# A two-layer transformer block on eight cores: feed-forward product as 268 + 268 columns, all row-maximum masks in VectorE's maximum instruction, new order of work

## The chip, the cores and the metric

One Trainium2 chip with eight cores runs the same program on each core. Four batch rows are shared by eight cores, two cores a row, and no core talks to another. A core has TensorE (matmuls, PE in the profile, with its weight loads as PEld), VectorE (DVE), ScalarE (ACT), GpSimd (POOL) and SyncE (SP), which issues the DMAs. The metric is the device time of the slowest core in microseconds (us).

## What is computed

The reference applies four residual steps to x of shape (4, 512, 512): attention with a block-sparse mask that for 512 tokens is simply causal, a feed-forward step, causal attention with other weights, and the same feed-forward step again.

```python
x = x + attn_a(layernorm(x))    # 32 heads of 16, 8 key heads, rotary, causal softmax
x = x + ffn(layernorm(x))
x = x + attn_b(layernorm(x))
x = x + ffn(layernorm(x))

def ffn(x):
    result = x @ W_base.T + b_base                       # 512 columns
    ax = x @ A_w.T                                       # 16 columns
    probs = softmax(x @ router_w.T)                      # 8 columns
    mixed = einsum('bseq,bse->bsq', einsum('bsr,erq->bseq', ax, cores), probs)
    return result + (mixed @ B_w.T) * 2
```

All of it is float32. The weights enter in two parts (hi and lo) that together keep float32's accuracy, so each product of 512 rows takes 12 matmuls for a tile: four pieces of x_hi with w_hi, four with w_lo, four of x_lo with w_hi.

## The kernel before

**Tiles.** A core computes the first layer for all 512 tokens of its batch row (tiles n = 0 to 3 of 128 tokens) and the second layer for its own half (tiles 4 and 5). Keys and values of the second layer are computed for all four tiles (steps xP, KV, KT2). Attention runs in halves hf = 0, 1 of four key heads.

**A tile's way.** xT transposes the normalised rows, QKV multiplies, rope and head split follow (VectorE, GpSimd, ScalarE; the activations that write `qslot` and `kslot` are the split's first part, VectorE's subtractions on the same tiles its second), QT transposes the heads. `nat` computes scores in natural form, only to find each row's maximum (VectorE, `row_max`). The maxima of a half are transposed (MT, the matmul with `rowmax`), scaled on ScalarE and stored by two DMAs as an additional row of QT. S are the scores in transposed form, ScalarE's exponential writes `probs`, PV multiplies by the values, `ctx`, CT and cT bring the context back, O is the dense product.

**Row maxima.** A bank of PSUM holds 512 columns. As long as two heads' keys fit (`two_in_bank`: tiles 0, 1 and 4), a unit is a pair of heads: one matmul for both, then one matmul with `sel_sb` and `neg_sb` (or `neg_own_sb`) that adds the causal mask, and one reduction on VectorE over both. Otherwise (tiles 2, 3, 5) a unit is one head, without a mask matmul, and VectorE's maximum instruction (`tensor_tensor_reduce`, shown as CUSTOM_DVE_ANT_0, followed by a read of the accumulator) adds the mask `seen` while it reduces. There are 48 pair units and 96 single ones.

**Feed-forward.** `wf` holds 512 columns of W_base and then 24 of A_w and router_w. Step F24 multiplies the 24 columns (12 matmuls) into a bank of its own. The router (VectorE copies them, `f24`, and takes the maximum, ScalarE takes the exponential, VectorE mixes, TensorE transposes u, ScalarE copies uT) runs beside step F, which multiplies the 512 columns (12 matmuls). Step L adds uT times `lora_sb`, and VectorE adds the bank to the rows (`residual`). Tiles 4 and 5 end the program.

**Order.** The order of steps on each engine is written out as strings of letters (ORDER); each letter is the next step of its kind. Units use four PSUM banks (`work`) in turn in TensorE's order. A unit that is drained late on VectorE or ScalarE stops TensorE at the fourth unit after it. Weights come in chunks through two staging places: SP issues the load (W), ScalarE writes the high part (H), VectorE (first four chunks) or GpSimd writes the low part, and only then is the place free.

## Time and profile before

| | us |
|---|---|
| median of 3 runs | 237.05 (236.91 to 237.28) |
| the profiled execution | 236.28 |
| its span, slowest core (core 1) | 234.5 |
| spans of the eight cores | 230.9 to 234.5 |
| busy: TensorE / its weight loads | 219.9 / 155.4 |
| busy: VectorE / ScalarE / GpSimd | 158.5 / 141.5 / 72.5 |
| granted TensorE clock, mean of the core | 0.985 |

A row of a timeline gives the start in us from the span's start, the length, engine, line, operation, what it writes and reads, and how many instructions are merged; in brackets the engine's idle time before it and what ended it. Matmuls overlap, so what one costs on a busy TensorE is the distance between two starts, not its length. Lines are those of the kernel before. `stage` is the weights' staging place.

### The profile page before, as it was taken

How to read it: one execution, taken by the hardware profiler on the slowest of the kernel's cores; microseconds unless marked ns; L12 is line 12 of the kernel's file. 1: busy time of each engine (PE TensorE's matmuls, PEld its weight loads, DVE VectorE, ACT ScalarE, POOL GpSimd, SP SyncE). 2: the span in 40 equal slices, each digit the busy share in tenths (PEclk: the TensorE clock that was granted, in tenths of full speed). 3: DMA queues.
4: the chain of work that ended last, by engine and by line, in shares of the span. 5: the costliest groups of instructions: out<-in, count | busy, mean ns of one | idle time of the engine just before them, and what ended most of it. 6: DMA issues, size and time to landing. Idle time of an engine off the chain costs nothing.

```text
span 234.5 us, 3991 instructions; the slowest of 8 cores (230.9 to 234.5 us)
## 1 busy us (share of the span) xinstructions
PE 219.9 (94%) x1362; PEld 155.4 (66%) x1362; DVE 158.5 (68%) x470; ACT 141.5 (60%) x299; POOL 72.5 (31%) x88
## 2 busy tenths in 40 slices
PE   7559989999999999999999999999999999999983
PEld 5359777874666755567577568887785664756861
DVE  1176994998979899689455606565979998334531
ACT  2550579578775486967926394446569856775130
POOL 3732492349230250510372511333340700000040
PEclk9967999999999999999999999999999999999999
DMA  5986200000510001220022100000000000000002
GB/s 102 310 214 170 90 5 4 3 1 1 191 67 4 0 11 60 67 68 4 0 98 85 46 0 3 0 22 0 27 1 3 3 1 0 4 0 1 0 3 89
DMA packets 7252, 10.32 MB, mean 44 GB/s; under 512 B 2144, under 2 KB 3760, under 8 KB 7232
## 3 DMA queue, kind: packets, MB, share of 16 engines
q1 hardware_dynamic: 7232, 10.06, 14.6%
q8 instruction: 11, 0.18, 0.3%
q14 instruction: 9, 0.07, 0.1%
HBM read 8.91 MB, written 0.52 MB: 40 GB/s over the span
## 4 chain that ended last, share of the span: by engine, by line
PE 77%; DVE 10%; DMA 6%; ACT 3%; SPq 2%; issue 1%; POOL 1%; ACTq 0%
PE scores L894 11%; PE ctx_ps L913 10%; PE work L810 10%; PE work L812 10%; PE work L816 9%; PE work L793 9%; PE work L863 9%; PE scores L899 4%; DMA x_sb<-in_x 3%; DVE rowmax L1110 3%; PE work L995 2%; DMA stage<-in_wf 2%; DVE work L1106 2%; ACT xn L615 1%; DVE stats L1029 1%
## 5 line engine op out<-in xcount | busy, mean ns | idle before, releaser
L685 ACT ACTIVATE probs<-scores 128x512 f32<-128x512 f32 (+1 forms) x128 | 65.9, 572 | 25.1 <-PE scores L894 14.4
L894 PE MATMUL scores<-QT,KT 128*128 128x512 f32 (+1 forms) x128 | 46.4, 427 | 0.2 <-ACT probs L685 0.2
L863 PE MATMUL work<-KT,QT 128*128 128x384 f32 (+11 forms) x144 | 43.0, 383 | 0.9 <-ACT KT L664 0.7
L1106 DVE CUSTOM_DVE_ANT_0 work<-work,seen_sb 128x288 f32<-128x288 f32 (+7 forms) x64 | 34.9, 605 | 4.2 <-PE work L863 3.8
L863 PEld LDWEIGHTS work<-KT,QT 128*128 128x128 f32 x144 | 25.1, 191 | 9.0 <-issue 2.2
L913 PE MATMUL ctx_ps<-probs,V 128*32 128x512 f32 (+1 forms) x256 | 29.9, 574 | 0.0
L542 POOL TENSOR_TENSOR rot<-qk,sin_sb 128x160 f32<-128x160 f32 (+1 forms) x24 | 13.9, 598 | 46.1 <-DVE qk L1052 32.7
L894 PEld LDWEIGHTS scores<-QT,KT 128*128 128x128 f32 x128 | 23.4, 190 | 5.6 <-ACT probs L685 2.4
L523 POOL TENSOR_TENSOR rstd<-veps,neghalf 128x1 f32<-128x1 f32 x14 | 8.5, 605 | 60.2 <-DVE veps L1031 60.2
L810 PE MATMUL work<-w_hi,xT_hi 128*128 128x384 f32 (+1 forms) x64 | 21.2, 347 | 0.3 <-ACT xT_hi L621 0.2
L1110 DVE TENSOR_REDUCE rowmax<-work 128x2 f32<-128x128 f32 (+7 forms) x48 | 19.9, 463 | 1.3 <-PE work L872 0.9
L812 PE MATMUL work<-w_lo,xT_hi 128*128 128x384 f32 (+1 forms) x64 | 19.7, 325 | 0.0
L1106 DVE CUSTOM_DVE_ANT_0 work<-work,seen_own_sb 128x320 f32<-128x320 f32 (+3 forms) x32 | 17.9, 624 | 0.0
L810 PE MATMUL work<-wf_hi,fT_hi 128*128 128x24 f32 (+1 forms) x48 | 15.2, 329 | 0.0
L812 PE MATMUL work<-wf_lo,fT_hi 128*128 128x24 f32 (+1 forms) x48 | 15.1, 327 | 0.0
L607 ACT ACTIVATE QT<-work 128x512 fp32r<-128x512 f32 x24 | 13.1, 599 | 3.1 <-PE work L793 2.7
L793 PE MATMUL work<-ident_sb,xn 128*128 128x128 f32 x56 | 8.9, 288 | 6.3 <-ACT xn L615 6.0
L566 POOL TENSOR_TENSOR w_lo<-stage,w_hi 128x768 fp32r<-128x768 f32 x4 | 7.4, 1850 | 23.0 <-ACT w_hi L632 23.0
L810 PEld LDWEIGHTS work<-w_hi,xT_hi 128*128 128x128 f32 x64 | 13.1, 204 | 2.1 <-issue 1.6
L1029 DVE BATCH_NORM_STATS2 stats<-x_sb 128x6 f32<-128x512 f32 x12 | 8.3, 690 | 8.7 <-DMA x_sb<-in_x 8.6
L615 ACT ACTIVATE xn<-x_sb,offset,rstd 128x512 f32<-128x512 f32 x12 | 9.6, 815 | 7.2 <-DVE offset L1037 7.1
L913 PEld LDWEIGHTS ctx_ps<-probs,V 128*32 128x32 f32 x256 | 6.0, 108 | 11.6 <-issue 6.2
(116 smaller groups left out, 442.5 us busy)
## 6 DMA issues: line engine op xcount, KB each, us to landing
stage<-in_w SPq DMA_DIRECT2D x6, 384.0 KB, 3.1
stage<-in_wd SPq DMA_DIRECT2D x4, 512.0 KB, 6.7
stage<-in_wf SPq DMA_DIRECT2D x2, 536.0 KB, 5.3
x_sb<-in_x SPq DMA_DIRECT2D x4, 256.0 KB, 6.3
probs<-in_w SPq DMA_DIRECT2D x2, 384.0 KB, 7.1
x_own<-x_sb SPq DMA_DIRECT2D x4, 128.0 KB, 2.5
out_x<-x_own SPq DMA_DIRECT2D x2, 256.0 KB, 2.1
b_sb<-in_b SPq DMA_DIRECT2D x1, 384.0 KB, 8.4
```

The costliest lines, as they stand in the source:

```text
L542: ins = nc.gpsimd.tensor_tensor(dst[:, :, e, :], src[:, :, 1 - e, :], tab[:, e, :].unsqueeze(1).to_broadcast([P, heads, HALF]), ALU.mult)
L607: nc.scalar.activation(dst, src, ACT.Copy, scale=scale).then_inc(work_drained[BANK_OF[unit]], 1)
L685: nc.scalar.activation(probs[:, s % RING, lo:hi], scores[:, s % SCORE_BANKS, lo:hi], ACT.Exp).then_inc(exp_done, 1)
L793: ins = nc.tensor.transpose(dst[:, k * P:(k + 1) * P], piece, ident[:])
L810: nc.tensor.matmul(dst, turned[0][:, k, columns], weights[0][:, k, first:first + width], start=(opens and k == pieces[0]), stop=False)
L812: nc.tensor.matmul(dst, turned[0][:, k, columns], weights[1][:, k, first:first + width], start=False, stop=False)
L816: ins = nc.tensor.matmul(dst, turned[1][:, k, columns], weights[0][:, k, first:first + width], start=False, stop=(closes and k == pieces[-1]))
L863: ins = nc.tensor.matmul(bank(unit)[:, 0:len(gs) * keys], QT[:, n % QRING, q, j * P:(j + 1) * P], KT[:, layer, gs[0]:gs[-1] + 1, 0:keys], ...
L894: ins = nc.tensor.matmul(scores[:, s % SCORE_BANKS, lo:hi], KT[:, layer, g, i * P:(i + 1) * P], QT[:, n % QRING, g // 2, lo:hi], start=Tru ...
L913: ins = nc.tensor.matmul(ctx_ps[VW * c:VW * (c + 1), lo:hi], V[:, layer, i, GH * hf + c, :], probs[:, (s + c) % RING, lo:hi], start=(i == ...
L1106: drained(nc.vector.tensor_tensor_reduce(bank(unit)[:, 0:keys], bank(unit)[:, 0:keys], seen[:, BANK - keys:BANK], 1.0, MASKED, ALU.add, AL ...
L1110: drained(nc.vector.tensor_reduce(rowmax[:, hf, e:e + len(gs), gs[0] % GH // 2, j], bank(unit)[:, 0:len(gs) * keys].rearrange("p (g k) -> ...
```

## The change

Three edits and a new order.

1. The 24 small columns move to the front of `wf`. Step F24 now multiplies the first 268 columns (24 small ones and the left 244 of W_base), step F the other 268. F's bank holds 268 columns of product; L writes two matmuls, one that adds to these 268 and one that writes the LoRA part of the left 244 columns into the bank's rest. VectorE adds the left 244 columns from F24's bank within the router step (F24's bank stays in use until then), and after L two sums, of 244 and 268 columns.
2. Pair units have no mask matmul. VectorE takes each head of the pair with its own maximum instruction. The three tables of the mask matmuls and their loads go; the two warming matmuls ahead of a few maxima read other tables.
3. All five ORDER strings are new.

```diff
@@ ORDER (one of five strings) @@
     "gpsimd": spelled("gpsimd",
-        "aaddddaaeeddIdIeeIdpIIpIIIqqpAqADDdpdAqADdDdIIppqq"),
+        "aaddaddaddIdIeedpeeIqIpqIIpIIAAqDdpqADdADdDdIIpqpq"),
@@ block.sync @@
-            sp.dma_start(sel_sb[:], sel).then_inc(masks_loaded, 16)
-            sp.dma_start(neg_sb[:], neg).then_inc(masks_loaded, 16)
...
-            sp.dma_start(neg_own_sb[:], neg_own).then_inc(layer2_loaded, 16)
@@ natural (TensorE) @@
-                for unit in units:
-                    if len(unit[4]) == 1:
-                        continue
-                    count = len(unit[4])
-                    dst = bank(unit)[:, 0:count * keys].rearrange("q (g k) -> q g k", g=count)
-                    close_unit(nc.tensor.matmul(dst[:, :, keys - diagonal:keys], sel_sb[:], minus[:, 0:count, :],
-                                                start=False, stop=True), unit)
+                    close_unit(nc.tensor.matmul(bank(unit)[:, 0:len(gs) * keys], QT[:, n % QRING, q, j * P:(j + 1) * P],
+                                                KT[:, layer, gs[0]:gs[-1] + 1, 0:keys], start=True, stop=True), unit)
@@ feed-forward (TensorE) @@
-                    product(step, (fT_hi, fT_lo), tile_columns(n), (wf_hi, wf_lo), HID, FFN_SMALL, ("fT", n))
+                    product(step, (fT_hi, fT_lo), tile_columns(n), (wf_hi, wf_lo), 0, FFN_HALF, ("fT", n))
...
-                    product(step, (fT_hi, fT_lo), tile_columns(n), (wf_hi, wf_lo), 0, HID, ("fT", n), closes=False)
+                    product(step, (fT_hi, fT_lo), tile_columns(n), (wf_hi, wf_lo), FFN_HALF, FFN_HALF, ("fT", n), closes=False)
...
-                    close_unit(nc.tensor.matmul(bank(("F", n)), uT[:, n % 2, :], lora_sb[:], start=False, stop=True), ("F", n))
+                    nc.tensor.matmul(bank(("F", n))[:, 0:FFN_HALF], uT[:, n % 2, :], lora_sb[:, FFN_LEFT:HID], start=False, stop=True)
+                    close_unit(nc.tensor.matmul(bank(("F", n))[:, FFN_HALF:BANK], uT[:, n % 2, :], lora_sb[:, 0:FFN_LEFT],
+                                                start=True, stop=True), ("F", n))
@@ row_max (VectorE) @@
-                drained(nc.vector.tensor_reduce(
-                    rowmax[:, hf, e:e + len(gs), gs[0] % GH // 2, j],
-                    bank(unit)[:, 0:len(gs) * keys].rearrange("p (g k) -> p g k", g=len(gs)), AX_X, ALU.max), unit)
+                for place, g in enumerate(gs):
+                    columns = bank(unit)[:, place * keys:(place + 1) * keys]
+                    ins = nc.vector.tensor_tensor_reduce(columns, columns, seen[:, BANK - keys:BANK], 1.0, MASKED, ALU.add, ALU.max,
+                                                         rowmax[:, hf, g % 2, g % GH // 2, j:j + 1])
+                drained(ins, unit)
@@ residual and router (VectorE) @@
+            def residual_turned(n):
+                unit = ("F", n)
+
+                wait_drained(dve, work_drained, ("F24", n))
+                wait_filled(dve, work_filled, unit)
+                left, right = rows_of(n)[:, 0:FFN_LEFT], rows_of(n)[:, FFN_LEFT:HID]
+                nc.vector.tensor_tensor(left, bank(unit)[:, FFN_HALF:BANK], left, ALU.add)
+                drained(nc.vector.tensor_tensor(right, bank(unit)[:, 0:FFN_HALF], right, ALU.add), unit)
...
-                drained(nc.vector.tensor_copy(f24[:, n % 2, :], bank(unit)[:, 0:FFN_SMALL]), unit)
-
-                wait_drained(dve, work_drained, unit)
+                wait_mark(mark(nc.vector.tensor_copy(f24[:, n % 2, :], bank(unit)[:, 0:FFN_SMALL])))
                 nc.vector.tensor_reduce(negmx[:], f24[:, n % 2, RANK:FFN_SMALL], AX_X, ALU.max,
                                         negate=True).then_inc(negmx_ready, 1)
+                left = rows_of(n)[:, 0:FFN_LEFT]
+
+                dve.wait_ge(bias_added[1], n + 1)
+                drained(nc.vector.tensor_tensor(left, bank(unit)[:, FFN_SMALL:FFN_HALF], left, ALU.add), unit)
```

**ScalarE at the start of the program.** `w_hi` are the first four weight chunks, `wd_hi` the two halves of the dense weights, `qslot` and `kslot` the first part of the head split. Before:

```order
L632 ACTIVATE w_hi<-stage 128x2x384 x2
L615 ACTIVATE xn<-x_sb,offset,rstd 128x512
L621 ACTIVATE xT_hi<-work 128x4x128
L632 ACTIVATE w_hi<-probs 128x2x384 x2
L711 ACTIVATE ident_r<-ident_sb 128x128
L638 ACTIVATE qslot<-roped 128x32x16
L643 ACTIVATE kslot<-roped 128x4x32
```

After:

```order
L628 ACTIVATE w_hi<-stage 128x2x384
L611 ACTIVATE xn<-x_sb,offset,rstd 128x512
L628 ACTIVATE w_hi<-stage 128x2x384
L628 ACTIVATE w_hi<-probs 128x2x384 x2
L617 ACTIVATE xT_hi<-work 128x4x128
L628 ACTIVATE wd_hi<-stage 128x1024 x2
L707 ACTIVATE ident_r<-ident_sb 128x128
L634 ACTIVATE qslot<-roped 128x32x16
L639 ACTIVATE kslot<-roped 128x4x32
```

Both `wd_hi` activations now stand ahead of the first head split; before, the first came after the transposed maxima of tile 0 and the second within tile 1's scores.

**VectorE at the last maxima of tile 1**, between the head split of tile 2 (`qslot`, `kslot`) and the maxima of tile 2 (288 columns). Before:

```order
L1072 TENSOR_TENSOR qslot<-roped,qslot 128x16x16
L1075 TENSOR_TENSOR kslot<-roped,kslot 128x4x16
L1110 TENSOR_REDUCE rowmax<-work 128x2 x2
L1106 ISA work,rowmax<-work,seen_sb 128x288
L1106 ISA rowmax 128x1
```

After:

```order
L1059 TENSOR_TENSOR qslot<-roped,qslot 128x16x16
L1062 TENSOR_TENSOR kslot<-roped,kslot 128x4x16
L1093 ISA work,rowmax<-work,seen_sb 128x256
L1093 ISA rowmax 128x1
L1093 ISA work,rowmax<-work,seen_sb 128x256
L1093 ISA rowmax 128x1
```

The two reductions (two units of two heads) have become four maximum instructions, each with its accumulator read; the first two of the four are shown, and tile 2's maxima follow as before.

**TensorE at the end of the program**, where tile 5's dense product (`wd`) meets tile 4's feed-forward products (`wf`); `ctxn` is the transpose ahead of the dense product. Before:

```order
L810 MATMUL work<-wf_hi,fT_hi 128x24
L812 MATMUL work<-wf_lo,fT_hi 128x24
L816 MATMUL work<-wf_hi,fT_lo 128x24 x4
L793 MATMUL work<-ident_sb,ctxn 128x128 x2
L810 MATMUL work<-wd_hi,cT_hi 128x512
L812 MATMUL work<-wd_lo,cT_hi 128x512
```

After:

```order
L806 MATMUL work<-wd_hi,cT_hi 128x512
L808 MATMUL work<-wd_lo,cT_hi 128x512
L812 MATMUL work<-wd_hi,cT_lo 128x512 x2
L806 MATMUL work<-wf_hi,fT_hi 128x268
L808 MATMUL work<-wf_lo,fT_hi 128x268
```

The small product of tile 4 stood between two transposes ahead of tile 5's dense product; now both its products, of 268 columns each, follow the dense product. The last rows of the program are the same for tile 5: 24 matmuls of 268 columns, the transpose of u and two LoRA matmuls.

## Rows read from the trace of the kernel before

**Rows 1.** Busy us by stage: length, PE, PEld, DVE, ACT, POOL, clock, DMA share, GB/s.

```profile
28.00:56.00 28.00, 26.61 (x193) 19.95 (x192) 23.91 (x62) 20.83 (x44) 14.17 (x16) 1.00 0.01 3
...
118.00:165.00 47.00, 47.00 (x295) 36.28 (x291) 24.96 (x72) 24.78 (x61) 16.61 (x23) 1.00 0.09 33
165.00:178.00 13.00, 12.53 (x96) 10.19 (x97) 10.68 (x29) 8.81 (x19) 4.59 (x10) 1.00 0.03 9
178.00:198.00 20.00, 19.80 (x132) 11.62 (x131) 19.90 (x69) 14.81 (x32) 4.78 (x2) 1.00 0.01 2
```

**Rows 2.** Timeline of TensorE, 118 to 147 us: start, length, line, operation.

```profile
118.23 0.26 PE L812 MATMUL work<-wf_lo,fT_hi 128*128 128x24 f32 x1
...
118.90 0.26 PE L812 MATMUL work<-wf_lo,fT_hi 128*128 128x24 f32 x1
...
124.03 0.39 PE L810 MATMUL work<-wf_hi,fT_hi 128*128 128x512 f32 x1
...
125.20 0.40 PE L812 MATMUL work<-wf_lo,fT_hi 128*128 128x512 f32 x1
...
145.93 0.28 PE L810 MATMUL work<-w_hi,xT_hi 128*128 128x256 f32 x1
...
146.52 0.28 PE L812 MATMUL work<-w_lo,xT_hi 128*128 128x256 f32 x1
```

**Rows 3.** Timeline of all engines in the tail.

```profile
227.95 0.35 DVE L1168 SCALAR_TENSOR_TENSOR u<-e,erec,f 128x128 f32<-128x128 f32 x1
...
229.52 0.27 PE L793 MATMUL work<-ident_sb,u 128*128 128x128 f32 x1
```

**Rows 4.** Timeline of TensorE at a mask matmul pair of tile 0.

```profile
33.11 0.23 PE L872 MATMUL work<-neg_sb,sel_sb 128*128 128x64 bf16 x2
33.18 0.45 PE L863 MATMUL work<-KT,QT 128*128 128x192 f32 x2
```

**Rows 5.** Timeline of VectorE at the second layer's maxima.

```profile
177.04 1.29 DVE L1110 TENSOR_REDUCE rowmax<-work 128x2 f32<-128x512 f32 x2 [0.27 <-PE work L872]
178.26 0.50 DVE L1106 CUSTOM_DVE_ANT_0 work<-work,seen_own_sb 128x320 f32<-128x320 f32 x1
...
181.34 0.60 DVE L1106 CUSTOM_DVE_ANT_0 work<-work,seen_own_sb 128x384 f32<-128x384 f32 x1
...
181.86 0.60 DVE L1106 CUSTOM_DVE_ANT_0 work<-work,seen_own_sb 128x384 f32<-128x384 f32 x1
...
184.82 0.73 DVE L1106 CUSTOM_DVE_ANT_0 work<-work,seen_own_sb 128x512 f32<-128x512 f32 x1
...
185.47 0.73 DVE L1106 CUSTOM_DVE_ANT_0 work<-work,seen_own_sb 128x512 f32<-128x512 f32 x1
```

**Rows 6.** Waits of VectorE from 32 to 56 us: total, times, longest.

```profile
DVE V L1049 <- PE work L816: 1.8, 1, 1.8
DVE xT_lo L1176 <- ACT xT_hi L621: 1.1, 1, 1.1
```

**Rows 7.** Timeline of SP, the DMA queue, at the start.

```profile
7.42 0.93 SPq L459 DMA_DIRECT2D sel_sb<-in_sel  x1
...
16.95 1.20 SPq L442 DMA_DIRECT2D stage<-in_wd  x2
```

**Rows 8.** What touches stage from 16.8 to 38.5 us (both loads of wd).

```profile
L632 ACT ACTIVATE wd_hi<-stage x1: 1044/1044/1044, 37.3 to 37.3; 128x1024 fp32r<-128x1024 f32 x1
...
DMA to landing us min/median/max: 8.9/9.2/9.5
```

**Rows 9.** Timeline of all engines at the first head split.

```profile
23.33 0.63 ACT L638 ACTIVATE qslot<-roped 128x512 fp32r<-128x512 f32 x1 [5.75 <-DVE roped L1064]
...
24.59 0.21 DVE L1075 TENSOR_TENSOR kslot<-roped,kslot 128x64 fp32r<-128x64 f32 x1
...
25.64 0.55 PE L793 MATMUL work<-ident_r,qslot 128*128 128x128 f32 x5
```

**Rows 10.** Chain of work that ended last, 56 to 67 us: start, length, what.

```profile
58.60 5.70 DMA stage<-in_wf
```

More of the change, by code:

```diff
@@ L853, in natural @@
             def natural(n, hf, j, pair):
-                keys, diagonal, layer = keys_of(n, j), key_step(n), layer_of(n)
-                minus = neg_own_sb if own_tile(n) else neg_sb
+                keys, layer = keys_of(n, j), layer_of(n)
                 last_keys = [("KT2", t) for t in range(key_tiles(n))][-SHARE:] if own_tile(n) else [("KT", n, hf)]
-                units = natural_units(n, hf, j, pair)
-                for unit in units:
+                for unit in natural_units(n, hf, j, pair):
                     gs = unit[4]
@@ L862, in natural @@
                     open_unit(unit, [("QT", n, q)] + last_keys)
-                    ins = nc.tensor.matmul(bank(unit)[:, 0:len(gs) * keys], QT[:, n % QRING, q, j * P:(j + 1) * P],
-                                     KT[:, layer, gs[0]:gs[-1] + 1, 0:keys], start=True, stop=len(gs) == 1)
-                    if len(gs) == 1:
-                        close_unit(ins, unit)
-                for unit in units:
-                    if len(unit[4]) == 1:
-                        continue
-                    count = len(unit[4])
-                    dst = bank(unit)[:, 0:count * keys].rearrange("q (g k) -> q g k", g=count)
-                    close_unit(nc.tensor.matmul(dst[:, :, keys - diagonal:keys], sel_sb[:], minus[:, 0:count, :],
-                                                start=False, stop=True), unit)
+                    close_unit(nc.tensor.matmul(bank(unit)[:, 0:len(gs) * keys], QT[:, n % QRING, q, j * P:(j + 1) * P],
+                                                KT[:, layer, gs[0]:gs[-1] + 1, 0:keys], start=True, stop=True), unit)
             def turn_max(n, hf):
@@ L1231, in _ @@
                 elif kind == "L":
-                    residual(("F", *at), 1)
+                    residual_turned(*at)
                 elif kind == "st3":
```

71 lines of the change are left out of this document (29 added, 42 removed).

## The prediction

> **What bounds the kernel now.** I read the busy time by stage first, then timelines at the places that the change touches. In the stretch of the feed-forward products (118 to 165 us) TensorE is busy for all of the 47.0 us and VectorE for 25.0: TensorE bounds it [rows 1]. Around the first row maxima (28 to 56 us) TensorE has 26.6 of 28.0 us and VectorE 23.9; in the second layer's (165 to 178) they have 12.5 and 10.7 of 13.0, and from 178 to 198 VectorE is busy for 19.9 of 20.0 us beside TensorE's 19.8 [rows 1]. So work taken from TensorE pays in full only from 118 to 165 us, and work given to VectorE costs from 28 to 56 and from 165 to 198.
>
> **The products.** A start-to-start distance is what a matmul costs on a busy TensorE. With 24 columns it is 0.112 us, where the weight load sets it (six steps from 118.23 to 118.90), with 512 columns 0.234 (five from 124.03 to 125.20), with 256 0.118 (five from 145.93 to 146.52) [rows 2]. For 268 columns I take 0.123, the 256-column distance by width. A tile had 12 x 0.112 + 12 x 0.234 = 4.15 us and gets 24 x 0.123 = 2.95: 1.2 less, 7.2 us over six tiles. Bounds: 0.118 and 0.135 a matmul, 1.3 and 0.9 us a tile. The LoRA matmul becomes two with the same columns in all: nothing, or 0.05 us a tile with its further weight loads.
>
> Against the change speaks the Trainium skill (TensorE: Matmul & The Clock Gate, Back-to-back issue gap), which gives a sustained 81 ns for 128 columns and 131 ns for 512. An estimate by it, 99 ns for 268, would make a tile 2.54 us before and 2.38 after, and the six would save 1.0 us. Here matmuls of 512 columns stand 0.234 us apart [rows 2], so the measurement decides.
>
> Tiles 0 to 3 have their products where TensorE is busy throughout: 4 x 1.2 = 4.8 us, of which I count 4.5, since the turn from tile 3 to the second layer's keys also hangs on VectorE and ScalarE. Tiles 4 and 5 have theirs in the tail. There, the first is now done in the shadow of tile 5's normalisation; it used to hold up a transpose a little (0.3 us). In the last one the transpose of u (229.52) waited for the product although u was ready at 227.95 + 0.35 [rows 3]. With 1.3 us less of product it waits for u, some 1.0 us earlier. The tail gives 1.3 us (0.8 to 1.8). The left part of the residual is added inside the router's step and hides under ScalarE's exponential; without that cover it would be 0.3 us on the last path. The final sum in two instructions costs 0.1.
>
> **The masks on TensorE.** All 48 mask matmuls go. A pair of them stands 0.07 us ahead of the next matmul [rows 4]: 48 x 0.035 = 1.7 us. They stand where VectorE sets the pace, so I count nothing on its own for them.
>
> **The masks on VectorE.** Two reductions of 512 columns take from 177.04 to 178.26, 0.61 each. The maximum instruction takes 0.52 at 384 columns and 0.65 at 512 [rows 5], 0.001 us a column, hence 0.385 at 256. Two of 256 in place of one reduction of 512: 0.77 against 0.61, +0.16, and the same at any width if the fixed part stays. 32 pairs in the first layer's tiles 0 and 1 add 5.2 us, 16 in tile 4 add 2.6. With few columns (32 to 128) the instruction isn't in the trace; if a floor of 0.25 us held instead of the 0.15 that the line gives at 32, tile 0 would cost up to 2 us more.
>
> Here too the Trainium skill speaks against the change: it puts some 125 ns on each VectorE instruction that reads PSUM and advises grouping (Perfetto Trace Analysis, Optimizing Scalar/DVE Operations). By that estimate the 48 added instructions cost 6.0 us, by the rows 7.8.
>
> Stage 28 to 56: VectorE's 23.9 us become 29.1. It had waited 1.8 us for the product of tile 2 and 1.1 us for its transposed columns [rows 6]; a slower VectorE meets these later, and the new order puts a maximum and the statistics of tile 3 in front of them, so some 3 us of its 4.1 us of idle time can be used. 29.1 + 1.1 - 28.0 = +2.2 us, between -1 (all idle used, masks gone) and +5.2 (none). Stage 165 to 198: 2.6 us more against 2.3 us idle before 178 and 0.1 after, and two context steps now come behind the last maxima: +1.0, between -0.5 and +2.6. Queued behind the maxima in VectorE's order are the bank drains for which TensorE's next transposes and products wait.
>
> **The new order at the start.** ScalarE now has both halves of the dense weights (wd_hi) ahead of the first head split (qslot). Their loads are issued from 16.95 to 18.15 us and land 8.9 and 9.5 us after their issue, at 25.9 and about 27.2, while the split ran at 23.33 [rows 7 to 9]. Three mask loads less on the same queue, of which the first takes 0.93 us to issue [rows 7], make their issue up to 1.9 us earlier. I take a landing of the second at 25.1, since the DMA engines are still busy with what was queued before. Then 1.0 us for its activation [rows 8], and the 1.5 us from the start of the split (23.33) to the end of VectorE's last part (24.59 + 0.21): TensorE can transpose heads at 27.6 instead of 25.64 [rows 9]. +1.9 us, between 0.3 (landing at 23.5) and 3.9 (landing as before). All later work on VectorE stands behind this.
>
> **The new order elsewhere.** Before, the load of wf, 5.70 us, stood in the chain of waits at 58.6 us, since ScalarE had its activations in front of exponentials [rows 10]. Now these activations come long after the load, behind exponentials of tile 2. Of the 5.70 us most lay beside other work, so what TensorE gets back is small; I take -0.8, between 0 and the 1.5 that the two activations themselves hold ScalarE beyond their landing. SP has the same loads between other shift-row DMAs (wf's first ahead of tile 1's first): its wait for GpSimd's split ends about when that DMA is due, so I count nothing; if it came late, 0.5 us.
>
> **The sum.** +1.9 (start) + 2.2 (first maxima) - 0.8 (wf) - 4.5 (products of tiles 0 to 3) + 1.0 (second layer's maxima) - 1.3 (tail) = -1.5 us. The profiled execution took 236.28 us with a span of 234.5; it becomes 234.8. The median of the runs, 237.05, lies 0.77 above the profiled one, so the forecast is 237.05 - 1.5 = 235.5 us.
>
> **The rivals.**
> 1. *The weights land in time* (233.6 us): without the term at the start, 1.9 us less. For it: ScalarE waited 5.75 us in front of the split, so there is room [rows 9], and the loads are queued earlier. Against: landing at 25.9 and 27.2 [rows 7, 8].
> 2. *TensorE bounds everything* (228.1): 7.2 + 1.7 = 8.9 us come off. Against it are the 19.9 of 20.0 us of VectorE [rows 1].
> 3. *The products' gain is partly covered* (237.0): only 3.0 of the 4.5 us count, as the chain from a tile's sum over its statistics, GpSimd, ScalarE and TensorE's transposes to the next keys doesn't get shorter. For it: VectorE and ScalarE wait in that stretch. Against: TensorE is never idle in it.
> 4. *VectorE takes over the bound* (240.3): its idle time lies in the wrong places and the pairs cost in full, 5.2 in place of 2.2 and 2.6 in place of 1.0, with 0.2 for small widths. TensorE has four banks for its units, and a drain that comes late stops it. It makes the kernel slower from where less than half of VectorE's idle time in 28 to 56 us is used. For it: 19.9 of 20.0. Against: the waits of 1.8 and 1.1 us [rows 6], which more work ahead of them would fill.
>
> **How the numbers follow.** A change of under 0.2% (0.47 us) can't be told from none here. Forecast (234.4 to 236.5): 38%. Rival 1 (232 to 234.4): 16%. Rival 2 (under 232): 6%. Rival 3: 17%, of which 14 are within 0.2% and 3 slower. Rival 4 (237.7 to 241.5): 23%. Faster 0.60, the same 0.14, slower 0.26. The range of 232.0 to 239.3 leaves out rival 2 and the upper part of rival 4, some 15%; the forecast's own range is 234.4 to 236.5.
>
> **What would show it.** For the steps: matmuls of 268 columns 0.12 us apart; 48 pairs of maximum instructions 0.16 us dearer than the reductions; an idle ScalarE ahead of wd_hi at about 24 us that ends with a DMA, and the first head transposes near 27.6 us; VectorE busy almost without a gap from 28 to 60 us; 118 to 165 us shorter by 4.5; the last transpose of u waiting for u and no longer for the product. Against them: wd_hi done before the head split is ready, gaps of VectorE of more than 2 us in the first maxima or of less than 0.5 us but an end of that stage after 62 us, or a stretch of tiles 0 to 3 that keeps its length.

## The result, and the profile after

| | before | changed |
|---|---|---|
| median, 6 runs each side | 236.98 us | 238.63 us (237.28 to 239.84) |
| ratio, 95% interval | | 1.0092 (1.0065 to 1.0118) |
| the profiled execution | 236.28 us | 238.19 us |
| spans of the eight cores | 230.9 to 234.5 us | 234.4 to 236.4 us |
| granted clock, mean of a core | 0.985 to 0.993 | 0.960 to 0.975 |

The kernel became slower by 0.9%, about 2.2 us, where 1.5 us less was forecast. The median of 236.98 and a few medians below hold one or two executions in which a die ran in a slower state, with or without the change; the ratios leave these out, and "by the ratios" below means a difference of two ratios, times 236.3 us. Run times below are those of the slowest core; the rows are of core 3 of the changed kernel, unless another is named.

The windows of [rows 1] in the changed kernel (length, PE, PEld, DVE, ACT, POOL, clock, DMA share, GB/s):

```profile
28.00:56.00 28.00, 27.12 (x138) 19.54 (x138) 24.47 (x142) 17.05 (x37) 8.90 (x11) 0.79 0.01 2
118.00:165.00 47.00, 46.92 (x327) 36.61 (x320) 26.26 (x79) 30.61 (x68) 15.41 (x21) 1.00 0.10 32
165.00:178.00 13.00, 11.80 (x86) 9.86 (x85) 11.72 (x69) 8.38 (x20) 5.05 (x11) 1.00 0.01 3
178.00:198.00 20.00, 19.16 (x116) 11.60 (x116) 19.06 (x73) 14.21 (x31) 4.69 (x2) 1.00 0.06 22
```

The figure to see is the clock of 0.79 in the first row, which was 1.00. TensorE is as busy as before (27.12 of 28.00 us) with fewer instructions (138 against 193): busy time doesn't tell slow matmuls from many. VectorE, which was to be packed, has 3.5 us to spare, and the view of waits from 28 to 57 us says on whom it waits:

```profile
DVE work L1093 <- PE work L857: 2.9, 5, 1.0
```

The timeline at the first head split, where [rows 9] were:

```profile
23.94 1.06 ACT L628 ACTIVATE wd_hi<-stage 128x1024 fp32r<-128x1024 f32 x1 [7.54 <-DMA stage<-in_wd]
25.25 1.06 ACT L628 ACTIVATE wd_hi<-stage 128x1024 fp32r<-128x1024 f32 x1 [0.25 <-DMA stage<-in_wd]
...
26.41 0.61 ACT L634 ACTIVATE qslot<-roped 128x512 fp32r<-128x512 f32 x1
...
27.26 0.43 DVE L1059 TENSOR_TENSOR qslot<-roped,qslot 128x256 fp32r<-128x256 f32 x1 [5.27 <-ACT kslot L639]
...
27.92 0.85 PE L789 MATMUL work<-ident_r,qslot 128*128 128x128 f32 x5 [4.29 <-issue]
```

ScalarE stood still for 7.54 us until the weights landed, with finished roped heads behind it. VectorE waited 5.27 us for the split, and TensorE stood idle for 4.29 us ("issue": the chain behind it is the split's). And this came behind it (windows of the changed kernel):

```profile
20.00:28.00 8.00, 3.71 (x22) 3.41 (x20) 2.62 (x9) 3.03 (x5) 2.42 (x4) 0.89 0.46 149
28.00:36.00 8.00, 8.00 (x34) 5.29 (x34) 6.34 (x35) 3.68 (x9) 2.48 (x4) 0.50 0.01 3
36.00:44.00 8.00, 7.21 (x38) 5.68 (x37) 6.59 (x48) 4.74 (x11) 0.80 (x2) 0.75 0.00 1
```

After the idle time the granted clock was 0.50, the 1.2 GHz level, for the whole of 28 to 36 us, and again for a part of 36 to 44. In the kernel before, it was 1.00 from 28 to 56 [rows 1]. The Trainium skill (TensorE: Matmul & The Clock Gate, HAM oscillation — how this bites in real kernels) describes this form: a wait for a DMA between two pieces of matmul work lets the clock drop, and the next piece starts cold. This trace agrees, with 4.29 us idle and then 0.50.

**A table of stages.** To compare kernels I read four landmarks on every core: the first transposes of heads (H), ScalarE's last `minus_max` of tile 1 (M1), its copy `uT` of tile 3 (U3), and its last `minus_max` of tile 5 (M5). Each entry is the median over the eight cores of the profiled execution, in us, so the entries add up to the span only nearly.

| run | start to H | H to M1 | M1 to U3 | U3 to M5 | M5 to end | span |
|---|---|---|---|---|---|---|
| before | 24.5 | 30.7 | 104.6 | 37.3 | 35.7 | 232.7 |
| changed | 27.7 | 34.4 | 99.6 | 38.1 | 34.8 | 235.0 |
| split_first | 23.2 | 32.9 | 99.7 | 38.1 | 34.8 | 228.6 |
| warm_gap | 28.2 | 32.7 | 99.7 | 38.4 | 34.9 | 233.6 |
| late_but_warm | 29.0 | 31.8 | 99.7 | 38.1 | 34.8 | 233.3 |
| warm_maxima | 22.7 | 31.9 | 99.7 | 38.1 | 34.8 | 227.2 |
| warm_start | 22.3 | 31.9 | 99.7 | 38.1 | 34.8 | 226.8 |
| new_order_masked | 23.0 | 31.8 | 99.7 | 37.6 | 34.9 | 227.7 |
| masked_and_warm | 23.6 | 31.7 | 99.7 | 37.6 | 34.9 | 227.6 |
| masked_all_warm | 22.1 | 31.7 | 99.7 | 37.6 | 34.9 | 226.0 |
| new_order_old_ffn | 23.1 | 33.1 | 104.5 | 38.0 | 36.0 | 234.4 |
| before_late_weights | 28.7 | 34.1 | 104.8 | 37.3 | 35.7 | 241.6 |
| before_masks_only | 23.7 | 35.0 | 104.2 | 38.3 | 35.7 | 237.6 |
| old_order_ffn | 23.4 | 30.7 | 106.0 | 37.4 | 35.9 | 234.7 |
| old_order_ffn_bias | 23.4 | 30.7 | 104.2 | 37.3 | 37.3 | 232.5 |
| old_order_both | 22.8 | 35.0 | 105.1 | 37.9 | 35.8 | 237.6 |

The first two lines are the result in short: the long middle and the tail gained 5.0 and 0.8 us, the start and the first maxima lost 3.2 and 3.7, the second layer's maxima 0.7.

The first column is the least certain. Five kernels of the table have the old start unchanged (before, before_masks_only, old_order_ffn, old_order_ffn_bias, old_order_both), and it took 22.8 to 24.5 us in their profiled executions. So a difference of less than some 1.7 us in it shows little, and the start's loss may be up to 4.9 us in place of 3.2.

### The profile page after: what moved, and what is told of

The parts are those of the page before. It is cut to its first block, busy times and chain, and to the rows that moved or that the text cites. A ratio compares the mean times of both kernels' runs of the same rounds, so it can differ in the third digit from the quotient of the medians.

```text
span 236.4 us, 4071 instructions; the slowest of 8 cores (234.4 to 236.4 us)
## 1 busy us (share of the span) xinstructions
PE 217.0 (92%) x1326; PEld 155.7 (66%) x1326; DVE 165.8 (70%) x626; ACT 141.5 (60%) x299; POOL 71.6 (30%) x88
## 4 chain that ended last, share of the span: by engine, by line
PE 70%; DMA 10%; DVE 10%; issue 3%; SPq 3%; ACT 3%; POOL 0%; DVEq 0%; ACTq 0%
PE scores L879 12%; PE ctx_ps L898 11%; PE work L857 11%; PE work L789 10%; PE work L806 6%; PE work L812 6%; PE work L808 6%; PE scores L884 4%; DMA stage<-in_wd 4%; DMA probs<-in_w 3%; DVE work L1093 3%; DMA QT<-minus_max 3%; PE scores L905 1%; PE work L980 1%; PE work L864 1%
## 5 line engine op out<-in xcount | busy, mean ns | idle before, releaser
L1093 DVE CUSTOM_DVE_ANT_0 work<-work,seen_sb 128x32 f32<-128x32 f32 (+15 forms) x128 | 52.0, 475 | 5.7 <-PE work L857 5.6
L857 PE MATMUL work<-KT,QT 128*128 128x384 f32 (+11 forms) x144 | 44.5, 396 | 0.8 <-ACT KT L660 0.3
L857 PEld LDWEIGHTS work<-KT,QT 128*128 128x128 f32 x144 | 26.6, 200 | 12.7 <-issue 5.2
L519 POOL TENSOR_TENSOR rstd<-veps,neghalf 128x1 f32<-128x1 f32 x14 | 7.8, 558 | 66.5 <-DVE veps L1018 66.5
L1093 DVE CUSTOM_DVE_ANT_0 work<-work,seen_own_sb 128x64 f32<-128x64 f32 (+7 forms) x64 | 27.0, 487 | 0.8 <-PE work L857 0.7
L1093 DVE DVE_READ_ACCUMULATOR2_ANT rowmax<- 128x1 f32 x192 | 26.6, 141 | 0.0
L789 PE MATMUL work<-ident_r,qslot 128*128 128x128 f32 x96 | 10.8, 262 | 4.3 <-issue 4.3
L789 PEld LDWEIGHTS work<-ident_r,qslot 128*128 128x128 f32 x96 | 9.8, 148 | 6.0 <-issue 5.4
L562 POOL TENSOR_TENSOR wd_lo<-stage,wd_hi 128x1024 fp32r<-128x1024 f32 x4 | 9.6, 2394 | 10.9 <-ACT wd_hi L628 10.9
L884 PE MATMUL scores<-later_sb,eye_sb 128*128 128x512 bf16 x32 | 12.7, 398 | 0.0
```

Source lines behind the costliest of these rows:

```text
L789: ins = nc.tensor.transpose(dst[:, k * P:(k + 1) * P], piece, ident[:])
L857: close_unit(nc.tensor.matmul(bank(unit)[:, 0:len(gs) * keys], QT[:, n % QRING, q, j * P:(j + 1) * P], KT[:, layer, gs[0]:gs[-1] + 1, 0:ke ...
L884: ins = nc.tensor.matmul(scores[:, s % SCORE_BANKS, lo:lo + mask.shape[-1]], eye_sb[:], mask[:], start=False, stop=True)
L1093: ins = nc.vector.tensor_tensor_reduce(columns, columns, seen[:, BANK - keys:BANK], 1.0, MASKED, ALU.add, ALU.max, rowmax[:, hf, g % 2, g ...
```

## The experiments

My theory after the two traces: ScalarE's wait for the dense weights makes TensorE idle, and the fall of its clock behind that costs as much again as the late start. The rival was that of the forecast: VectorE, with the dearer maxima, sets the pace.

### The wait taken out: split_first

```diff
-        "bcIbIIIcIIffgfgbigcfbijcjjjgjjwjjiffgj...
+        "bcIbIIIcffgfgbIigcfbijIcjjjgjjwjjiffgj...
```

(ScalarE's order; I is a weight chunk's high part, f a head split.)

> The changed kernel with one edit: ScalarE's two wd_hi activations stand behind the first head splits again (the first ahead of the transposed maxima of tile 0, the second behind them), instead of ahead of the first split. Nothing else moves. Theory 1 (the wait for the dense weights opens a gap of 4.3 us on TensorE, and the granted clock falls to 0.5 behind it for some 10 us): the gap and the half clock both vanish, the first head transposes start near 23.6 us in place of 27.9, and the time is 231 to 234 us (238.6 minus 2.3 for the later start, minus some 3.3 for the slow matmuls). Theory 2 (VectorE, with the dearer maxima, sets the pace from 28 to 60 us whatever TensorE does): VectorE's work still starts about 4 us earlier, but it had time to spare behind the gap; 236 to 238 us. If the wait isn't the cause at all: 238.6.

233.04 us, ratio to before 0.985 (0.9818 to 0.9881): by the ratios 5.7 us faster than the changed kernel, by two activations in another place, and faster than before. Theory 1 has the right total, but not its parts: it gave 2.3 us to the start and some 3.3 to the slow matmuls. Of the span's 6.4 us (235.0 to 228.6), 4.5 are the start and 1.6 the first maxima. Nothing behind M1 moved.

The half clock didn't vanish, though, as theory 1 had said it would. On seven of eight cores the clock fell once more, between 32 and 38 us, right behind tile 0's maxima, where TensorE's timeline (core 3) has gaps (core 5 fell there and again at 55.6 us, and was at 231.8 us with a granted clock of 0.973, while the others had 227.6 to 229.4 and 0.983 to 0.988):

```profile
23.06 0.79 PE L789 MATMUL work<-ident_r,qslot 128*128 128x128 f32 x8
...
29.79 0.38 PE L857 MATMUL work<-KT,QT 128*128 128x64 f32 x2 [0.67 <-ACT KT L660]
...
31.77 0.36 PE L857 MATMUL work<-KT,QT 128*128 128x192 f32 x1 [0.56 <-ACT minus_max L603]
```

### The wait left in, TensorE kept at work: warm_gap

```diff
+                    if at == [0, 0]:
+                        keep_warm(18, *zeros)
                     turn_qk(*at)
```

> The changed kernel with 18 matmuls of zeros (512 columns each, about 4.2 us at full clock) on TensorE ahead of the first head transposes, into a bank of scores that nobody uses then. The wait for the dense weights and the late start of the transposes stay as they are; only TensorE isn't idle in between. Theory 1 (the half clock behind the gap costs some 3 us on its own): granted clock stays at 1.0 from about 17 us to the end, 235 to 236 us. Theory 2 (VectorE sets the pace, the clock costs nothing): 238 to 239 us, no change, with the clock at 1.0 all the same. If the clock falls even so, it isn't the idle time that brings it down.

238.92 us, ratio to before 1.0109 (1.0078 to 1.0139): no gain over the changed kernel. The time missed theory 1's 235 to 236 us, and the clock didn't stay at 1.0. The cores tell more. On three of them (6, 2 and 4) the clock didn't fall again, and they had spans of 231.3, 232.1 and 232.9 us; on cores 0 and 1 it still fell, for 13.7 us and for 6.8 and 3.4, and they had 237.0 and 237.2. The windows of core 6 (first fence) and of core 0 (second):

```profile
28.00:32.00 4.00, 3.72 (x22) 2.04 (x20) 3.97 (x25) 2.33 (x6) 1.77 (x4) 1.00 0.02 6
32.00:36.00 4.00, 3.21 (x24) 2.49 (x24) 3.94 (x38) 2.80 (x6) 0.25 (x1) 1.00 0.00 0
```

```profile
28.00:32.00 4.00, 3.81 (x19) 1.99 (x19) 3.93 (x18) 2.44 (x6) 1.49 (x2) 0.82 0.01 4
32.00:36.00 4.00, 4.00 (x21) 3.18 (x20) 2.81 (x22) 2.26 (x6) 1.00 (x2) 0.50 0.01 2
```

At full clock VectorE has 3.94 of 4.00 us of work; at half clock 2.81, as it waits for matmuls. Both are the same program in the same execution, with their heads within 0.7 us of each other. So the clock has a price, and the metric, the slowest of eight cores, pays it as soon as one core falls. Why it fell on some cores has two parts. The 18 matmuls didn't fill the gap everywhere; the first head transposes of cores 0 and 1 (first and second row) still have idle time ahead of them, where core 6 has none:

```profile
27.90 0.84 PE L789 MATMUL work<-ident_r,qslot 128*128 128x128 f32 x8 [0.49 <-issue]
28.43 0.84 PE L789 MATMUL work<-ident_r,qslot 128*128 128x128 f32 x8 [1.17 <-issue]
```

On these two cores and on core 3 (1.04 us idle) the clock fell 1.4 to 2.6 us behind the first transposes. But core 4 had 1.19 us left and no fall, so the idle time that is left doesn't settle it alone. On cores 5 and 7, with nothing left, it fell for 3.4 us at 37.5 and 38.9 us, some 10 us behind their transposes. That is the place at which it falls in split_first, so the gaps in tile 0's maxima are the candidate for a second cause.

### That second place: warm_maxima

```diff
-                    if at[:2] == [0, 0]:
+                    if at[:2] == [0, 0] or at in ([0, 1, 0, 2], [0, 1, 2, 2]):
                         keep_warm(WARM_MAXIMA, eye_sb[:], later_sb[:])
```

> The run split_first (dense weights' activations behind the first head splits) with two more warming matmuls ahead of two maximum units of tile 0's second half, where TensorE stood idle for 0.67 and 0.56 us and the granted clock fell to 0.5 for 3.4 us or more on seven of eight cores. Theory 1 (thin TensorE work in the first maxima lets the clock fall, and the slowest core is the one where it falls longest): fewer cores fall, the slowest span goes from 231.8 to some 229, the time from 233.0 to 231 to 232. Rival (these falls cost nothing, since VectorE has the work there): 233.0 or up to 0.5 more for the added matmuls.

230.60 us, ratio 0.9761 (0.973 to 0.9791). Four matmuls that compute nothing took 2.1 us off split_first, by the ratios; in the median span it is 1.4, and the rest is the slowest core's. The fall behind tile 0's maxima is gone on all eight cores, so the gaps there were its cause; core 5 fell once, at 55 us, and had 230.0 us against 226.4 to 228.5.

### Both together in the changed kernel: late_but_warm

The wait for the weights stays; 20 matmuls ahead of the first transposes and the two pairs of warm_maxima are added.

> The changed kernel with its wait for the dense weights left in, and both warmings: 20 matmuls of zeros ahead of the first head transposes, and the two extra pairs of the run warm_maxima in tile 0's second half. It takes the clock's part out of the changed kernel and leaves the late start. In the run warm_gap the cores without a fall of the clock had spans of 231.3 to 232.9 us, those where it fell for 10 us or more 237.0 and 237.2. Theory (the two losses add up, and the clock's is the larger one for the slowest core): 233.5 to 235.5 us against 238.6 for the changed kernel and 230.6 for warm_maxima. Rival (the late start is all that counts): 238.

237.6 us, ratio 1.003 (0.9999 to 1.006): 2 to 4 us above what I wrote, and only 1.5 below the changed kernel. The profiled execution was the longest of the twelve (239.82 us). Six of its cores had no further fall, and spans of 231.6 to 233.6; core 7, whose weights landed last, kept 3.62 us of idle time, its clock fell, and it had 238.0. By stages the two losses separate: H to M1 takes 31.8 us, as in warm_maxima (31.9), against 34.4 in the changed kernel, so 2.6 us there are the clock's. But H comes at 29.0, 1.3 later than in the changed kernel: the 20 matmuls also hold up cores whose weights are early (on core 6 the heads were split at 25.6 us, and the transposes began at 27.60). That took back half of the gain.

### The same fault in the old kernel: before_late_weights

```diff
-        "bcIIbcIIffgfgibbgciIjwfjjjjcgjjjiffIgjj...
+        "bcIIbcIIIIffgfgibbgcijwfjjjjcgjjjiffgjj...
```

> The kernel before with one edit: both wd_hi activations ahead of the first head split, as in the changed kernel. Its loads are issued later than there and land at 25.9 and 27.2 us, so the first head transposes come at 30 to 31 us in place of 24.4 (mean of the cores): 5 to 6 us later. Theory (a late start alone, then the clock falls too, whatever masks and products do): 236.3 + 5.5 + 2 to 3 = 244 to 245 us, with half clock behind the gap on most cores. Rival (the clock falls only where the maxima's mask matmuls are gone): 241 to 242 and a clock of 1.0 throughout.

245.11 us, ratio 1.0332 (1.0292 to 1.0372), by it 7.9 us slower. Start to H is 28.7 us (4.2 more), H to M1 34.1 (3.4 more), all else is within 0.2 us of before. Masks and products of the old kernel, and the same picture (windows of core 1):

```profile
20.00:28.00 8.00, 4.28 (x25) 3.96 (x23) 2.98 (x10) 3.03 (x5) 1.20 (x3) 0.96 0.41 134
28.00:36.00 8.00, 7.86 (x35) 5.14 (x35) 5.22 (x17) 3.27 (x8) 3.62 (x6) 0.50 0.01 3
```

So this fall needs neither the masks' edit nor the products', only the late weights. The weights landed a little earlier than I expected from [rows 7, 8], so the start cost 4.2 and not 5.5.

### What the masks cost

before_masks_only: the old kernel and order, one maximum instruction for each head of a pair, no mask matmuls.

> The kernel before, in its old order, with one edit: pair units without the mask matmul and with a maximum instruction for each head instead of one reduction for both (the tables' loads stay). Theory of the prediction: 2.2 us more in the first maxima and 1.0 in the second layer's, so 240.2 us. Rival (VectorE's idle time can't be used): 7.8 us in full, 244 to 245 us. If narrow instructions cost less than I took and the masks' matmuls were on the path: 238 or less.

241.42 us, ratio 1.0227 (1.0191 to 1.0263): by the ratio 5.4 us more; in the stages 4.3 lie between H and M1 and 1.0 in the second layer. TensorE now waits for VectorE here, and that brings the clock down as well: windows of core 0,

```profile
28.00:32.00 4.00, 2.59 (x20) 1.95 (x18) 3.93 (x33) 2.54 (x7) 3.90 (x7) 1.00 0.02 6
32.00:36.00 4.00, 3.47 (x19) 2.59 (x20) 3.53 (x33) 3.12 (x7) 2.39 (x2) 0.91 0.01 2
36.00:40.00 4.00, 4.00 (x16) 2.63 (x15) 0.69 (x1) 3.73 (x9) 0.00 (x0) 0.67 0.02 4
```

with VectorE full, TensorE at 2.59 of 4.00 us, and then less than full clock. It fell on all eight cores near here, where the kernel before has no fall on any. This is rival 4's mechanism, at 4.3 of its 5.2 us and with the clock in it. No run splits the two. As an estimate: in split_first and new_order_masked cores with such a fall of 3.4 us have 0.8 to 1.5 us more in this stage than cores without (32.7 to 33.2 against 31.9, 32.8 to 33.2 against 31.7; core 5 of split_first, which fell twice, is left out), so the masks themselves would be about 3 of the 4.3.

new_order_masked: split_first with the pairs' mask matmul and reduction restored.

> The run split_first with the masks' edit undone: pair units have their mask matmul and one reduction for both heads, the tables are loaded again. Theory 1 (the maxima cost 1.0 to 2.0 us in the first layer and 0.7 in the second at full clock, and thin TensorE work costs some clock on top): 230 to 231.5 us against 233.0. Rival 1 (the order was fitted to the masks on VectorE, so that they cost nothing in it): 233. Rival 2 (masks on TensorE cost it 1.7 us where it is busy): 233.5 to 234.5.

231.14 us, ratio 0.9778 (0.9751 to 0.9806), by the ratios 1.7 us less than split_first. In the new order the masks cost little, and most of that is the clock: it fell behind tile 0's maxima on three cores, against seven in split_first. Windows from 28 to 56 us, new_order_masked (core 1) and then warm_maxima (core 6), both at full clock:

```profile
28.00:56.00 28.00, 26.41 (x185) 19.47 (x183) 22.93 (x61) 21.23 (x46) 10.79 (x12) 1.00 0.07 22
```

```profile
28.00:56.00 28.00, 26.57 (x156) 18.63 (x155) 27.05 (x139) 21.12 (x45) 12.09 (x12) 1.00 0.07 22
```

VectorE has 4.1 us more to do in warm_maxima, and H to M1 takes 31.7 and 31.9 us on these cores. The new order lets nearly all of it lie in VectorE's idle time.

masked_and_warm and masked_all_warm add the warmings of warm_maxima, and then those of warm_start (below), to new_order_masked.

> The run new_order_masked (split first, 268 + 268 columns, new order, mask matmuls and reductions as before) with the two extra pairs of warming matmuls. Theory (masks on VectorE cost 0.8 to 1.5 us in themselves, and the rest of the 1.9 us between split_first and new_order_masked was the clock): 230.2 to 230.8 us, the same as warm_maxima or 0.3 better, since two of eight cores still fell in the profile. Rival (the mask matmuls keep TensorE busy enough, warming only costs its 1 us): 231 to 232.

230.48 us, ratio 0.9737 (0.9707 to 0.9767): not to be told from warm_maxima (230.60).

> The run masked_and_warm (mask matmuls and reductions as before, 268 + 268 columns, new order, split first, warm maxima) with the ten further warming matmuls at the start. Theory (with the clock out of it the masks' edit costs the 0.3 us in the first maxima and 0.3 in the second layer's that the milestones of both runs differ by): 228.6 to 229.2 against warm_start's 229.2. Rival (the mask matmuls cost TensorE 1.7 us that the clock had hidden): 230.

228.69 us, ratio 0.9668 (0.9637 to 0.9699), and warm_start has 229.23; their intervals overlap. By stages, with the clock at full, the masks' edit costs 0.5 us in the second layer (38.1 against 37.6, with every core of either kernel within 0.1) and 0.2 in the first maxima (31.9 against 31.7). It gains nothing in either order. This is the fastest version found, 3.3% faster than before, and its eight cores lie within 0.6 us of each other:

```profile
core 3: 226.2 us, clock 1.000
...
core 6: 226.4 us, clock 0.997
core 7: 225.8 us, clock 1.000
```

### The clock at the start: warm_start

```diff
-WARM_START, WARM_SECOND, WARM_MAXIMA = 10, 8, 2
+WARM_START, WARM_SECOND, WARM_MAXIMA = 10, 18, 2
```

> The run warm_maxima with 18 in place of 8 warming matmuls ahead of tile 1's first transposes, where TensorE stands idle for 2.7 to 4.5 us on every core and the granted clock falls to 0.5 for 3.4 us or more at about 12 us on seven of eight. Ten more take 2.3 us at full clock. Theory: fewer cores fall there, their products of tile 0 (12 to 19 us) run at full clock, 0.5 to 1.0 us less: 229.6 to 230.1. Rival 1 (the products there wait for w_lo's pieces from VectorE anyway): 230.6. Rival 2 (where the clock is still low the added matmuls take twice as long and hold up the transposes): 231.

229.23 us, ratio 0.9706 (0.9665 to 0.9747), by the ratios 1.3 less than warm_maxima. Those two intervals overlap a little; the same ten matmuls between masked_and_warm and masked_all_warm give 1.6 us, and there the intervals don't overlap. No core's clock fell after its start, and the spans are 226.1 to 227.0 us. The median span gained only 0.4; the rest is the slowest core's.

The same edit in the kernel before (before_warm_start):

> The kernel before with 18 in place of 8 warming matmuls ahead of tile 1's first transposes, nothing else. In warm_maxima the same ten took 1.4 us off. Theory (the fall at 12 us costs that much in any version of the kernel): 236.4 minus 1.0 to 1.4, so 235.0 to 235.4. Rival (the old order waits elsewhere at the start): 236.4.

236.08 us, ratio 0.9983 (0.9944 to 1.0022): no difference that can be told. H is at 22.7 us, 1.8 before that of the kernel before, but other executions of the old start came to 22.8 without the ten matmuls. M1 to U3 and the tail have 0.4 and 0.6 more, and one core fell again at 32 us. Why the clock that was kept up at the start brought nothing here stays open.

### What the products are worth, and where

new_order_old_ffn: split_first with 512 and 24 columns again.

> The run split_first with the feed-forward edit undone: 512 and 24 columns, as before. From the stretch between the last transposed maxima of tile 1 and uT of tile 3, which was 105.2 us before and 99.7 after, and the tail (35.7 and 35.0): 233.0 + 5.5 + 0.7 = 239.2 us if all of the gain is the products'. If a part of it is the order's (the loads of wf no longer in the chain, 0.8 by the prediction): 238.4. If the new order gives most of it: 235.

237.29 us, ratio 1.0053 (1.0033 to 1.0072): the products give 4.8 us of time in the new order, by the ratios. By the median spans it is 5.8 (234.4 and 228.6), with 4.8 from M1 to U3 and 1.2 in the tail; the time shows less, as in split_first one core falls further behind the others (core 5 in the profiled execution). The order alone changes M1 to U3 by 0.1 (104.6 and 104.5).

old_order_ffn: the kernel before, 268 + 268 columns, and on GpSimd two bias sums earlier, those of tiles 0 and 4. With GpSimd's order left as it was (before_ffn_only) the program would never end: VectorE's left sum now waits for tile 0's bias, and that stands on GpSimd behind work that can't be done until VectorE is past its sum. So the products can't be put into the old order without a move on GpSimd.

> The kernel before in its old order with the feed-forward product as 268 + 268 columns alone; on GpSimd two bias sums stand earlier (that of tile 0 ahead of a weight chunk's low part, that of tile 4 ahead of tile 5's statistics), since the router step now waits for them. Theory of the prediction: 4.5 us less for tiles 0 to 3 and 1.3 in the tail: 5.8 less than before, 230.3 to 231. Rival (covered by the chain to the next keys): 3.0 and 0.8 less, 232.5. If the old order made the sums wait for GpSimd: less than 2 us.

239.25 us, ratio 1.0086 (1.0053 to 1.0119): by the ratio 2.0 us slower, where I expected 5.8 less. From M1 to U3 it takes 106.0 us. Core 5, whose clock didn't fall, shows the new wait (timeline of all engines):

```profile
151.22 0.87 POOL L544 TENSOR_TENSOR rot<-qk,sin_sb 128x128 f32<-128x128 f32 x2 [3.83 <-ACT qk L609]
...
152.05 0.55 POOL L525 TENSOR_TENSOR rstd<-veps,neghalf 128x1 f32<-128x1 f32 x1
...
152.55 0.95 POOL L511 MEMSET KT<- 128x1024 f32 x1
...
153.46 1.26 POOL L531 TENSOR_TENSOR x_sb<-x_sb,bf_sb 128x512 f32<-128x512 f32 x1
154.76 0.41 DVE L1172 TENSOR_TENSOR x_sb<-work,x_sb 128x244 f32<-128x244 f32 x1 [2.18 <-POOL x_sb L531]
...
155.22 0.40 PE L812 MATMUL work<-wf_hi,fT_hi 128*128 128x268 f32 x1 [2.06 <-DVE x_sb L1172]
```

The router step's left sum waits for GpSimd's bias, which stands behind three other pieces of work, and TensorE waits for the bank.

old_order_ffn_bias moves that one letter ahead of them.

```diff
-        "aaddddaaeeddIdIeeIdpIIpqIqIIpAqADDdpdAqADdDdIIpqpq"),
+        "aaddddaaeeddIdIeeIdpIIpqIqIIpAqADDdpqdAADdDdIIpqpq"),
```

> The run old_order_ffn with one more letter moved: on GpSimd the bias sum of tile 3 stands directly behind its statistics, ahead of the sine product of tile 4's second half and of the statistics and key clearing of the second layer. In old_order_ffn VectorE's left sum of tile 3 waited 2.18 us for that bias sum (153.50 to 154.73 on GpSimd, behind 0.87 + 0.50 + 0.90 us of other work), held F24's bank, and TensorE waited 2.1 us for it, in a stretch that was as long as before although its products had become shorter. Theory (the router step's new wait took the products' gain in the old order): the left sum comes up to 2.2 us earlier, TensorE's wait of 2.1 us goes, spans of cores without a fall of the clock go from 231.7 to some 229.7, the time from 239.2 to 237. Rival (the chain over statistics, transposes and keys has its own length, whatever the bias): unchanged, 239, with the same idle time under another name.

237.33 us, ratio 1.0044 (1.0017 to 1.0071). By the ratios that is 1.0 us less than old_order_ffn, with intervals that overlap; M1 to U3 is 1.8 shorter, where 2.2 at most was expected. The remaining waits of TensorE from 118 to 166 us (core 6; total, times, longest):

```profile
PE work L997 <- ACT uT L609: 1.2, 1, 1.2
PE work L795 <- ACT xn L617: 0.6, 1, 0.6
PE work L812 <- DVE x_sb L1172: 0.3, 1, 0.3
```

M1 to U3 takes 104.2 us against 104.6 before, where the products alone are some 4.8 shorter. So in the old order the gain mostly turned into waits for the router, the statistics and uT; these three hold 2.1 of it. On core 6 TensorE is idle for 2.7 us from M1 to U3, where in the kernel before (core 7) it has no idle time at all. Where the rest is stays open. The tail became 1.6 us longer (37.3 against 35.7): the clock fell near 220 us on six cores. The two cores without that fall have 35.8, so the products gain nothing in the old order's tail either.

old_order_both adds the masks to that.

> The run old_order_ffn_bias with the masks' edit added: both edits in the old order. Theory (in the old order the masks cost VectorE's stage the full 5.2 us, and the products bring back next to nothing): 237.3 + 5 = 242 to 243 us. By the prediction's sum without its terms for the order (2.2 + 1.0 - 4.5 - 1.3 = -2.6) it would be 233.8. Rival (the masks' price lies beside what TensorE now has free): 239.

241.30 us, ratio 1.0201 (1.0163 to 1.024). Both edits in the old order cost 4.8 us. warm_start, which has both, the new order without the wait for the weights, and the added matmuls, is 7.0 us faster than before. That isn't the worth of the two edits alone: in the new order the products give 4.8 us, and the masks cost 0.5 to 1.7.

## Why the prediction was wrong

| step of the sum | forecast | measured | of it |
|---|---|---|---|
| start | +1.9 (0.3 to 3.9) | +3.2 | late weights |
| first maxima | +2.2 (-1 to 5.2) | +3.7 | order 1.0, masks 0.2, clock 2.5 |
| wf and products of tiles 0 to 3 | -5.3 | -5.0 | products -4.8, order -0.1 |
| second layer's maxima | +1.0 (-0.5 to 2.6) | +0.7 | masks 0.5, order 0.3 |
| tail | -1.3 (-1.8 to -0.8) | -0.8 | products -1.2, order +0.3 |

The parts of the first maxima are differences in H to M1: 31.7 - 30.7 for the order (masked_all_warm against before), 31.9 - 31.7 for the masks (warm_start), 34.4 - 31.9 for the clock. Measured terms add up to +1.8, the spans differ by 2.3.

**The step that failed** is the one that isn't there: no term, bound or rival held a fall of TensorE's clock. "The new order at the start" followed the delay to TensorE's first head transposes and stopped. It put them at 27.6 us in place of 25.64 and priced that as lateness alone, +1.9; what TensorE's matmuls would cost behind the idle time it took as before. The clock added 2.5 us in the median, and more on the slowest cores (H to M1 took 36.9 us on core 5):

```profile
core 3: 236.4 us, clock 0.960
...
core 5: 236.4 us, clock 0.960
core 6: 234.4 us, clock 0.975
```

**The start's term was mis-sized, though its clock time was right.** The second load was put at 25.1 us and TensorE's transposes at 27.6; they came at 25.25 and 27.92. The mistake was what it was compared with. 25.64 [rows 9] is the slowest core before; the eight began between 23.1 and 25.6. In the changed kernel every core waits for its loads and begins between 27.2 and 28.6, so the median lost 3.2 us, or more (see the note under the table of stages). A row of one core was taken for the kernel. Rival 1, no wait at the start and 233.6 us, is near what split_first measured (233.04), but only once the activations had been moved: the loads didn't land in time.

**The first maxima: a wrong reason, near enough.** The clock aside, this stage lost 1.2 us where 2.2 were forecast, but 1.0 of it belongs to the order and 0.2 to the 32 dearer pairs. So that this term was near is luck. VectorE had 4.1 us more to do in this window and not 5.2 (27.05 against 22.93), and nearly all of that went into its idle time, of which I had allowed 3 us. The lower bound of -1 doesn't follow from its reason either: 29.1 us of VectorE's work in a stage of 28.0 leaves +1.1 with all idle time used. Rival 4 named waits that more work would fill, and in the old order it is what happens (before_masks_only). "VectorE busy almost without a gap from 28 to 60 us" was wrong for the changed kernel (24.47 of 28.00) and right for the warm one (27.05).

**The instructions' costs were right.** Products of 268 columns on TensorE, and maxima of 256 columns on VectorE:

```profile
127.70 0.28 PE L806 MATMUL work<-wf_hi,fT_hi 128*128 128x268 f32 x1
...
128.56 0.29 PE L808 MATMUL work<-wf_lo,fT_hi 128*128 128x268 f32 x1
```

```profile
61.34 0.46 DVE L1093 CUSTOM_DVE_ANT_0 work<-work,seen_sb 128x256 f32<-128x256 f32 x1
...
61.73 0.46 DVE L1093 CUSTOM_DVE_ANT_0 work<-work,seen_sb 128x256 f32<-128x256 f32 x1
```

Seven steps from 127.70 to 128.56 are 0.123 us each, the number of the prediction, and a maximum costs 0.39 where 0.385 was taken. The smallest have no floor of 0.25 us: those of 32 columns stand 0.11 to 0.12 apart. In all the 48 pairs make VectorE busy for 6.6 us more (165.7 in warm_start, 159.1 in masked_all_warm), between the prediction's two estimates of 6.0 and 7.8. The estimates by the Trainium skill (TensorE: Matmul & The Clock Gate, Back-to-back issue gap), which would have left 1.0 us of the products' gain, didn't come true.

**The products' gain was right for this order, by a reason that doesn't carry it.** The forecast was 4.5 + 1.3 = 5.8 us, and new_order_old_ffn shows 5.8 in the median span and 4.8 in the time. I argued from TensorE being busy for 47.0 of 47.0 us. In the old order that is just as true, and there the gain is near zero. Rival 3, the chain that doesn't get shorter, describes the old order; it also missed the new wait for GpSimd, 2.18 us on VectorE, as a thing that a position in a queue decides. "Hides under ScalarE's exponential" held only where the bias was early. The -0.8 us for wf isn't to be found: the order alone gives 0.1 in that stretch.

**The tail** gained 0.8 us, its lower bound: the products 1.2, and the new order took 0.3 back (36.0 against 35.7). The last transpose of u now waits for u, as the prediction said:

```profile
230.82 0.35 DVE L1162 SCALAR_TENSOR_TENSOR u<-e,erec,f 128x128 f32<-128x128 f32 x1
231.22 0.14 PEld L789 LDWEIGHTS work<-ident_sb,u 128*128 128x128 f32 x1 [0.29 <-DVE u L1162]
...
231.92 0.72 PE L980 MATMUL work<-lora_sb,uT 128*128 128x268 f32 x2 [0.37 <-ACT uT L603]
```

## What to carry to other kernels

Price a new idle stretch of TensorE twice, once as lateness and once for the slower matmuls behind it, and look at the granted clock of every core, since the slowest one makes the time. Put an engine's wait for a load behind the work that is ready: two activations in the wrong place cost 5.7 us here, and some 8 in the old kernel. Don't add up edits priced in one order for another: the products gave 4.8 us in the new order and nothing in the old one, the masks cost 5.4 in the old order and 0.5 to 1.7 in the new one, and the reason for the difference is who waits, not how long an instruction takes.

## What the runs showed of the hardware

- Matmuls that compute nothing can pay for themselves. Two pairs in tile 0's maxima took 2.1 us off (ratio 0.985 to 0.9761), ten more at the start 1.3 (to 0.9706). In the kernel before, the same ten gave nothing that can be told (0.9983).
- Idle times of 0.67 and 0.56 us close to each other were enough for a fall to 0.50 on seven of eight cores in split_first, and with matmuls in them no core fell there (warm_maxima).
- Whether the clock falls differs between cores that run the same program at the same time: in warm_gap the spans went from 231.3 to 237.2 us. A change that only makes a fall rarer on each core shows fully in the time only when it is gone on all eight.
- A share of busy time hides it: at half clock TensorE was busy for 8.00 of 8.00 us with 34 matmuls.
